# A fused attention and feed-forward block on one core: the first slot's order, and three swaps in every slot

**Profiler page.** One profiled execution on the slowest core, in us unless ns is written; L12 is line 12 of the kernel. 1 busy time (PEld: TensorE's weight loads), 2 busy tenths in 40 slices (PEclk: granted clock), 3 DMA queues, 4 the chain that ended last, 5 costly groups with the idle time before them and its releaser, 6 DMA issues.

```text
span 136.2 us, 3007 instructions
## 1 busy us (share of the span) xinstructions
PE 123.7 (91%) x963; PEld 97.4 (71%) x963; DVE 105.3 (77%) x305; ACT 93.8 (69%) x190; POOL 88.3 (65%) x102
## 2 busy tenths in 40 slices
PE   6979859958999899999999999999999999999950
PEld 2445726838968797879786977698779968896940
DVE  0776994899889996979797779957894679869562
ACT  1456943489488958887887778796879684877340
POOL 4566634376498349866896769865995666457062
PEclk9999986999999999999999999999999999999998
DMA  4935102001502131204120412030022102000202
GB/s 137 257 85 197 54 20 79 5 0 39 153 8 79 32 101 60 82 20 127 49 77 1 159 38 72 13 98 17 0 77 60 63 0 77 24 19 0 84 0 77
DMA packets 12545, 8.65 MB, mean 63 GB/s; under 512 B 2193, under 2 KB 10898, under 8 KB 12530
## 3 DMA queue, kind: packets, MB, share of 16 engines
q1 hardware_dynamic: 10672, 6.80, 16.7%
q10 hardware_dynamic: 1858, 1.66, 4.8%
HBM read 5.36 MB, written 2.11 MB: 55 GB/s over the span
## 4 chain that ended last, share of the span: by engine, by line
PE 45%; issue 17%; POOL 17%; DVE 15%; ACT 2%; POOLq 1%; DVEq 0%; ACTq 0%
PE ps L1032 7%; PE ps L1002 4%; PE ps L870 4%; PE ps L933 4%; POOL Z L333 4%; PE ps L974 3%; PE ps L984 3%; PE ps L994 3%; DVE xa L461 3%; POOL rest L367 3%; POOL xb L353 3%; POOL lqs L344 3%; DVE xk L501 3%; DVE gated L531 2%; PE ps L959 2%
## 5 line engine op out<-in xcount | busy, mean ns | idle before, releaser
L344 POOL TENSOR_TENSOR lqs<-qb,lqs 32x512 fp32r<-32x512 f32 x8 | 10.1, 1267 | 11.6 <-issue 7.8
L1032 PE MATMUL ps<-wo,gated 128*128 128x128 f32 x128 | 15.9, 277 | 0.9 <-DVE gated L531 0.8
L1002 PEld LDWEIGHTS ps<-a,v 128*128 128x128 f32 x128 | 15.4, 192 | 1.0 <-issue 0.4
L1032 PEld LDWEIGHTS ps<-wo,gated 128*128 128x128 f32 x128 | 14.9, 192 | 1.5 <-issue 1.4
L1002 PE MATMUL ps<-a,v 128*128 128x128 f32 x128 | 15.7, 276 | 0.0
L296 POOL TENSOR_TENSOR rstd<-var,mhalf 128x8 f32<-128x8 f32 x7 | 11.6, 1657 | 4.4 <-DVE var L446 4.4
L374 POOL TENSOR_TENSOR rstd<-var,mhalf 128x4 f32<-128x4 f32 x7 | 7.1, 1020 | 10.9 <-DVE var L552 10.9
L753 ACT ACTIVATE v<-ps 128x512 f32<-128x512 f32 x16 | 9.4, 595 | 6.7 <-PE ps L945 6.0
L905 PE MATMUL ps<-xhi,whi 128*128 128x512 f32 x24 | 13.1, 545 | 0.7 <-issue 0.7
L558 DVE SCALAR_TENSOR_TENSOR Y<-o,rstd,rest 128x128 f32<-128x128 f32 x32 | 13.4, 477 | 0.4 <-POOL rstd L422 0.3
L984 PEld LDWEIGHTS ps<-w,xr 128*128 128x128 f32 x64 | 9.3, 209 | 4.4 <-issue 4.4
(11 more groups left out here) (109 smaller groups left out, 336.3 us busy)
## 6 DMA issues: line engine op xcount, KB each, us to landing
X<-in_x SPq DMA_DIRECT2D x7, 256.0 KB, 4.2
Q<-ratio_rows SPq DMA_DIRECT2D x7, 256.0 KB, 3.4
out_y<-Y SPq DMA_DIRECT2D x7, 256.0 KB, 2.2
lqs<-lqs ACTq DMA_DIRECT2D x8, 64.0 KB, 2.1
ratio_rows<-qT SPq DMA_DIRECT2D x28, 0.5 KB
kb<-kl ACTq DMA_DIRECT2D x7, 64.0 KB, 2.0
w<-in_weights SPq DMA_DIRECT2D x1, 320.0 KB, 9.6
w<-in_weights SPq DMA_DIRECT2D x1, 288.0 KB, 3.6
```

The costliest lines, as they stand in the source:

```text
L344: pool.tensor_tensor(lqs[QK:2 * QK, :], qb[0:QK, :], lqs[0:QK, :].bitcast(F32), ALU.subtract).then_inc(lq_ready, 1)
L1002: pe.matmul(p_att[:, c, tile(t)], v[:, t, c * P:(c + 1) * P], a2[:, t, :], start=(t == 0), stop=False, skip_group_check=True)
L1032: last = pe.matmul(bank[:, tile(t)], gated[:, c, tile(t)], wo[:, c, :], start=False, stop=(c == EC - 1), skip_group_check=True)
```

**Starting point.**

| what | value |
|---|---|
| median of 3 runs (lowest, highest) | 138.61 us (138.19, 139.77) |
| profiled execution: time, span of the trace | 138.18 us, 136.2 us |
| mean granted TensorE clock, of full speed | 0.985 |
| granted clock at 15 to 20 us, at 20 to 25 us, at 40 to 125 us | 0.95, 0.71, 1.00 |
| TensorE matmul busy | 123.7 us (91%) |
| DVE, ACT, POOL busy | 105.3, 93.8, 88.3 us (77%, 69%, 65%) |
| scores (L959) of units 0 and 1 start at | 15.57 and 35.82 us |
| scores of the last two units, on the chain of waits, start at | 107.59 and 121.77 us |
| mixing products of unit 1, at full clock: L974 x2, L984 x8 | 1.02 and 1.05 us |

**Reference program.**

```python
xn = _layernorm(x)
# attention branch
h = _ln(xn, ln1_w, ln1_b)
qk = _silu(h @ Wqk.T + bqk); v = _silu(h @ Wv.T + bv)          # 32 and 256 wide
quad_q, lin_q, quad_k, lin_k = map(_rope, heads of (qk * gamma + beta))
attn = relu(quad_q @ quad_k.T / 64 + bias) ** 2                 # groups of 64 rows
quad_out = attn @ vg                                            # vg: v in groups
lin_kv = sum over the sequence of lin_k.T @ v / 256;  lin_out = lin_q @ lin_kv
out = _silu(h @ Wg.T + bg) * (quad_out + lin_out)
a = _ln(out @ Wo.T + bo, ln2_w, ln2_b)
# feed-forward branch, x_prev is xn shifted by one row
xr = mu_r * xn + (1 - mu_r) * x_prev;  xk = mu_k * xn + (1 - mu_k) * x_prev
f = sigmoid(xr @ W_r.T) * (square(relu(xk @ W_k.T)) @ W_v.T)
return x + a + f
```

**Change tried.** Four things are moved. In slot 0, unit 1 is normalised directly behind unit 0 on DVE, statistics of unit 2 and the low part of unit 1 come earlier, the residual of unit 0 comes later on POOL, and the subtraction that centres the output weights goes from DVE to ACT (DVE keeps the sums). In every slot TensorE projects qk of the next unit ahead of the keys-by-values products, with ACT's order following; POOL makes `Z` ahead of `step`; DVE gates ahead of mixing. At the end POOL adds the last unit's residual in one operation in place of two halves.

```diff
@@ -387,8 +387,8 @@
             half_ratios(1)
             ratios(1)
             steps(0)
-            residuals(0)
-            low_queries(0, xb_ready, 1)
+            pool.wait_ge(mix_ready, 2)
+            low_queries(0, step_ready, 1)
 
             for u in range(units):
                 if u:
@@ -396,28 +396,24 @@
                     residuals(u)
                 if u + 2 < units:
                     rstds(u + 2)
-                if u + 1 < units:
-                    steps(u + 1)
-                if u + 2 < units:
                     shifts(u + 2)
                     half_ratios(u + 2)
                 if u + 1 < units:
                     rotary_inputs(u + 1)
+                    steps(u + 1)
                 if u + 2 < units:
                     ratios(u + 2)
                 squares(u)
+                if u == 0:
+                    residuals(0)
+                    pool.wait_ge(xb_ready, 1)
                 if u + 1 < units:
                     low_queries(u + 1, kact_ready, u + 1)
                     rests(u)
 
-            pool.wait_ge(ffn_ready, units)
-            pool.wait_ge(xb_ready, units)
-            pool.wait_ge(y_ready, NT * final)
+            rests(final)
             for h in range(2):
                 half = slice(h * HT, (h + 1) * HT)
-                wide = slice(h * HT * D, (h + 1) * HT * D)
-                pool.tensor_tensor(rest[:, wide], ffn[:, wide], xb[:, half, :].rearrange("p t d -> p (t d)"),
-                                   ALU.add).then_inc(rest_ready, 1)
                 pool.wait_ge(var3_ready, final + h + 1)
                 pool.tensor_tensor(rstd3[:, half], var3[:, half], mhalf[:, 0, half], ALU.pow
                                    ).then_inc(rstd3_ready, 1)
@@ -585,29 +581,21 @@
                 dve.tensor_tensor(pbias[:], vec[:, V_BG:V_BG + EC + 1], p_column,
                                   ALU.add).then_inc(pbias_ready, 1)
 
-            def centre_output():
-
+            def output_means():
                 dve.wait_ge(w_rest_loaded, 16)
-                dve.tensor_scalar(wf[:], w[:, W_F:W_F + D], 0.5, None, ALU.mult).then_inc(wf_ready, 1)
                 dve.tensor_reduce(wo_sum[:], w[:, W_O:W_O + EC * D].rearrange("p (c d) -> p c d", c=EC),
                                   AXIS.X, ALU.add).then_inc(sums_ready, 1)
                 dve.wait_ge(row_loaded, 16)
                 dve.tensor_reduce(bo_sum[:], row[:, R_BO:R_BO + D], AXIS.X, ALU.add).then_inc(sums_ready, 1)
                 dve.wait_ge(sums_ready, 2)
-                dve.tensor_scalar(wo_sum[:], wo_sum[:], 1.0 / D, None, ALU.mult).then_inc(means_ready, 1)
-                dve.tensor_scalar(bo_sum[:], bo_sum[:], 1.0 / D, None, ALU.mult).then_inc(means_ready, 1)
-                dve.wait_ge(means_ready, 2)
-                for c in range(EC):
-                    dve.tensor_scalar(wo[:, c, :], w[:, W_O + c * D:W_O + (c + 1) * D],
-                                      wo_sum[:, c:c + 1], None, ALU.subtract).then_inc(wo_ready, 1)
-                dve.tensor_scalar(bo[:], row[:, R_BO:R_BO + D], bo_sum[:, 0:1], None, ALU.subtract
-                                  ).then_inc(wo_ready, 1)
+                dve.tensor_scalar(wo_sum[:], wo_sum[:], -1.0 / D, None, ALU.mult).then_inc(means_ready, 1)
+                dve.tensor_scalar(bo_sum[:], bo_sum[:], -1.0 / D, None, ALU.mult).then_inc(means_ready, 1)
 
             stats(0)
             variances(0)
             wide_columns()
+            normalize(0)
             split_weights()
-            normalize(0)
             column_biases()
             stats(1)
             low_part(0)
@@ -618,20 +606,20 @@
                               rope[0:2 * QK, :].unsqueeze(1).to_broadcast([2 * QK, NB, SEQ]),
                               ALU.mult).then_inc(Z_ready, 1)
             normalize_mixed()
+            flip_ratios(1)
+            normalize(1)
             transposed_mixed()
-            normalize(1)
-            flip_ratios(1)
+            stats(2)
             mix(0)
 
             for u in range(units):
                 if u == 0:
                     linear_keys(0)
-                    stats(2)
+                    low_part(1)
                     variances(2)
-                    low_part(1)
+                    rescale(1)
+                    output_means()
                     low_kv(0)
-                    rescale(1)
-                    centre_output()
                 else:
                     if u + 2 < units:
                         stats(u + 2)
@@ -644,10 +632,10 @@
                     output(u - 1)
                     low_kv(u)
                 if u + 1 < units:
-                    mix(u + 1)
+                    gate(u)
                     if u + 2 < units:
                         flip_ratios(u + 2)
-                    gate(u)
+                    mix(u + 1)
                     feed_forward(u)
 
             u = final
@@ -676,7 +664,7 @@
                 if t % HT == 0:
                     dve.wait_ge(rstd3_ready, u + t // HT + 1)
                     dve.wait_ge(o1_ready, u + t // HT + 1)
-                    dve.wait_ge(rest_ready, u + t // HT + 1)
+                    dve.wait_ge(rest_ready, u + 1)
                 normalized(u, t)
 
         @block.scalar
@@ -787,6 +775,17 @@
                 for b in range(NB):
                     act.activation(kvs[0:2 * QK, b, :], p_kv[2 * b * QK:2 * (b + 1) * QK, 0:E],
                                    ACT.Identity, scale=1.0 / SEQ).then_inc(kvh_ready, 1)
+
+            def centre_output():
+
+                act.wait_ge(w_rest_loaded, 16)
+                act.activation(wf[:], w[:, W_F:W_F + D], ACT.Identity, scale=0.5).then_inc(wf_ready, 1)
+                act.wait_ge(means_ready, 2)
+                for c in range(EC):
+                    act.activation(wo[:, c, :], w[:, W_O + c * D:W_O + (c + 1) * D], ACT.Identity,
+                                   bias=wo_sum[:, c:c + 1]).then_inc(wo_ready, 1)
+                act.activation(bo[:], row[:, R_BO:R_BO + D], ACT.Identity, bias=bo_sum[:, 0:1]
+                               ).then_inc(wo_ready, 1)
 
             def output_bias(u, banks):
                 act.wait_ge(wo_ready, EC + 1)
@@ -835,9 +834,11 @@
                 scores_square(u)
                 keys_relu(u)
                 sigmoid(u)
-                high_kv(u)
                 if u + 1 < units:
                     silu_qk(u + 1)
+                high_kv(u)
+                if u == 0:
+                    centre_output()
                 if u + 2 < units:
                     normalize(u + 2)
                 output_bias(u, [p_o] if u < final else p_last)
@@ -951,7 +952,9 @@
                     pe.wait_ge(flip_loaded, 16)
                     pe.wait_ge(bias_loaded, 16)
                     pe.wait_ge(setup_pool, 5 + NB)
-                pe.wait_ge(heads_ready, 3 * u + 2)
+                    pe.wait_ge(heads_ready, 1)
+                else:
+                    pe.wait_ge(heads_ready, 3 * u + 2)
                 pe.wait_ge(k_copied, 16 * (u + 1))
                 for t in range(NT):
                     for h in range(HG):
@@ -1052,9 +1055,9 @@
                     transposes(u + 1)
                 mix_keys(u)
                 receptance(u)
-                keys_by_values(u)
                 if u + 1 < units:
                     project_qk(u + 1)
+                keys_by_values(u)
                 quadratic(u)
                 linear(u)
                 if u + 1 < units:
```

**Forecast.** TensorE was taken to bound the kernel wherever the pipeline is full. 138.6 - 5.2 (slot 0) - 0.2 (steady slots) - 0.3 (end) = 132.9 us; forecast 133.2 us, allowing some new small wait, range 131.8 to 135.4.

**Outcome.** Faster: a run takes 7.0% less time than it did.

| | before | after |
|---|---|---|
| median (lowest, highest) | 139.19 us (138.19, 139.81) | 129.67 us (128.61, 129.74) |
| ratio, 95% interval | | 0.9305 (0.9222 to 0.9387) |
| span of the trace | 136.2 us | 127.1 us |

A forecast was written before the change was run, and what follows sets the result against it.

The forecast's parts named there:

- Slot 0, forecast 5.2 us: In slot 0, closing TensorE's waits and keeping its clock up returns 6.1 us, less 0.9 us allowed for ACT: 5.2 us.
- the 6.1 us: Slot 0's excess over a full slot, 20.25 against 14.18 us, attributed to TensorE's waits and products slowed by the clock.
- The 0.9 us set aside for late value biases: Allowance against the slot 0 gain: ACT gets four more operations there and may hand over value biases late.
- The full slots, forecast 0.2 us: Steady slots can give at most their 1.4% of TensorE idle time, of which 0.2 us was counted.
- The two swaps only add slack: In the steady slots, two of the swaps were claimed to add only slack; 0.2 us was counted there altogether.
- The end, forecast 0.3 us: At the end, the single residual sum lets the last two inverse roots follow each other sooner: 0.3 us.
- The case for slower: Without the qk projection's cover, kvs come 0.9 us late in seven slots: 6.3 us lost, 139.5 us; slower had chance 0.03.

**Why the forecast was too cautious.**

The main cause of the measured outcome is slot 0, the stretch from the scores of unit 0 to those of unit 1. It went from 20.25 to 14.64 us, 5.6 of the 9.1 us by which the span shrank, and 4.7 us of this are lost again when unit 1 is normalised late on DVE, with POOL's long sums beside it. The second cause is a loop between the engines that had set the pace of the full slots, which last from one unit's scores to the next: five of them gave 2.6 us. The forecast was 133.2 us and the kernel took 129.67 us; most of the difference is in the full slots.

**Slot 0, forecast 5.2 us: right in mechanism, 0.4 us short.** The forecast said that normalising unit 1 was slow while POOL worked beside it, and that right behind unit 0 it would take 1.1 us. It went from 3.89 to 1.07 us, TensorE's waits of 1.01, 0.52 and 1.71 us vanished, the granted clock at 20 to 25 us rose from 0.71 to 1.00, and the mixing products took 1.10 and 1.05 us instead of 1.85 and 1.92. With the late normalisation and POOL's old order put back in the kernel after, slot 0 took 19.33 us: these two together carry 4.7 us. With the normalisation late but POOL's long sums still held back it took 1.83 us, so POOL's work beside it does set its length. With the first slot rebuilt and no swap, slot 0 took 15.74 us, with a wait of 1.50 us for Z left in it. The forecast expected earlier variances, qk and Z and the centring off DVE to remove that wait; with only gating ahead of mixing added, slot 0 took 14.70 us and the wait was 0.48 us, with neither qk nor Z moved.

The sum for slot 0 was weaker than its result. The waits and the slow products that it names add up to 4.9 us, not to the 6.1 us it takes them for, and the 14.18 us of its full slot is the last one, while the others took 14.01 to 14.69 us. That it came within 0.4 us is in part luck. The 0.9 us set aside for late value biases was 0.18 us; in slot 6, too, the value projection began 0.30 us later than in the other full slots (12.52 against 12.22 us into the slot), behind a DMA issue on ACT of 0.94 instead of 0.51 us, and slot 6 gained only 0.06 us. And 0.45 us came ahead of slot 0, where the scores no longer wait 0.31 us for a copy they do not read; the forecast had no term for it.

**The full slots, forecast 0.2 us: the step that failed.** It said: "The steady slots can give at most their 1.4% of idle time, of which I count 0.2 us; the two swaps there only add slack". They gave 2.63 us in slots 1 to 5, where the sum had 0.2 us for all of them. Two things were wrong. First, the busy share hid time. Whenever TensorE waited for Z, its next weight load waited too, and part of that is shown as busy matmul. In every slot before, this load started 0.11 or 0.12 us after Z's end, also where no idle time is shown (in slot 2 Z ended at 57.85 us and the load started at 57.97). The loads and matmuls of the rotary product, before:

```profile
72.30 0.30 PEld L933 LDWEIGHTS ps<-Z,heads 128*128 128x128 f32 x2 [0.45 <-issue]
```
```profile
72.33 1.10 PE L933 MATMUL ps<-Z,heads 128*128 128x512 f32 x2 [0.28 <-POOL Z L333]
```

and after, where Z had ended 0.88 us before the load, and the load starts 0.12 us ahead of the matmul:

```profile
64.65 0.31 PEld L934 LDWEIGHTS ps<-Z,heads 128*128 128x128 f32 x2
```
```profile
64.77 1.02 PE L934 MATMUL ps<-Z,heads 128*128 128x512 f32 x2
```

On the chain of waits this product takes 1.06 us before (in the slot where no idle time is shown) and 0.86 us after. 0.28 us idle and 0.20 us hidden make 0.48 of the 0.53 us by which 14.34 exceeds 13.81. Even a full share proves nothing: with gating ahead of mixing added to the rebuilt first slot, TensorE was shown busy for 20.00 of 20 us while a slot took 14.01 us. The Trainium skill, "TensorE: Matmul & The Clock Gate", section "Step-by-step: what each phase is for", says that a weight load can be pulled ahead of matmuls still in flight; the trace agrees, with the load behind the wait before and ahead of the matmul after.

Second, TensorE was not the limit there. POOL before, in one full slot:

```profile
65.31 1.02 POOL L374 TENSOR_TENSOR rstd<-var,mhalf 128x4 f32<-128x4 f32 x1 [1.65 <-DVE var L552]
66.31 1.27 POOL L353 TENSOR_TENSOR xb<-X,row 128x512 f32<-128x512 f32 x1
67.54 1.64 POOL L296 TENSOR_TENSOR rstd<-var,mhalf 128x8 f32<-128x8 f32 x1
69.16 1.04 POOL L326 TENSOR_TENSOR step<-xnT 128x512 f32<-128x512 f32 x1
...
70.59 1.59 POOL L333 TENSOR_TENSOR Z<-s,cst 64x512 f32<-64x512 f32 x1
```

The way back to the next inverse root, DVE and then POOL, is:

```profile
75.86 0.69 DVE L539 SCALAR_TENSOR_TENSOR ffn<-rt,ps 128x512 f32<-128x512 f32 x1 [1.50 <-PE ps L1021]
```
```profile
79.65 1.02 POOL L374 TENSOR_TENSOR rstd<-var,mhalf 128x4 f32<-128x4 f32 x1 [1.66 <-DVE var L552]
```

From the first inverse root to the end of Z it is 6.87 us, in which POOL hardly pauses. From there over the rotary product, the projections, the feed-forward product, for which DVE waits 1.50 us, and DVE's statistics, for which POOL waits 1.66 us, to the next inverse root it is 7.47 us: a loop of 14.34 us, which is the slot. This second half is read from the timelines; the profile's chain of waits takes another way there, over POOL's own list, with 3.2 us in it that it puts down to no work. Slots 1 and 2 before ran differently: slot 1 (14.69 us) had a wait of 0.43 us for the gating behind the mixing, and slot 2 (14.01 us) only the hidden part. That the loop set the pace is borne out by a run: gating ahead of mixing, added alone to the rebuilt first slot, shortened it. Z no longer ran beside the mixing and took 1.27 instead of 1.64 us, and the full slots fell from 14.34 to 14.01 us, by 0.33 where Z had lost 0.37. With qk early as well slots 2 to 4 took 13.87 to 13.91, and with Z ahead of step too 13.81. So gating's place carries 0.33 of the 0.53 us, though not by what it computes.

**"The two swaps only add slack" was also wrong of Z.** Z ahead of step, with qk late and mixing still ahead of gating, made the full slots 15.54 us and the kernel 145.64 us. POOL waited 1.38 us for s with step behind Z, and DVE held the gating back behind that step. The change moves qk and gating as well; which of the two makes Z's place harmless was not tried.

**The end, forecast 0.3 us:** 0.35 us, right. The other runs bear it out: the last stretch took 14.50 to 14.57 us in every trace with the residual in two halves, and 14.09 to 14.16 us in every trace with one sum. **The case for slower**, kvs late for the linear products by 0.9 us in each slot, did not occur in the kernel after (with step ahead of Z again it did once, for 0.41 us). DVE after:

```profile
62.95 0.87 DVE L516 SCALAR_TENSOR_TENSOR kvs<-ps,kvs 32x256 fp32r<-32x256 f32 x2 [0.93 <-ACT kvs L776]
```

They end at 63.82 us, 0.39 us ahead of the linear products at 64.21.

What stays open: how the early qk projection and Z's place share the last 0.2 us of a full slot in another order, and what the centring's move to ACT gave by itself. A bound for the second: slot 0 took 19.73 us with the three swaps alone, and 19.33 us with everything changed but the normalisation's place and POOL's order, so where the normalisation is late the centring and the other moves of slot 0 give 0.4 us together.

**What to carry to other kernels.**

A TensorE that is shown 98.6% busy, or even 100%, may still be paced by a loop through the other engines: compare the period of a slot with the sum of TensorE's own work at its best durations, and look for the weight load that starts only after a wait. Follow such a loop once round before judging a swap, and check what waits behind the operation that is moved forward: here Z ahead of step, without the moves of qk and gating, took a kernel from 0.962 to 1.049 of the time before the change. Where the first slot leaves a gap, look for DVE operations that run beside POOL's: here 3.2 us of waits came with 1.7 us more for the products behind them, in part at a granted clock of 0.71.

**What the runs showed of the hardware.**

DVE can be held up by POOL for more than one of POOL's operations. Besides a two-column operation that took 3.43 us, across four of POOL's operations that followed each other closely, instead of the 0.17 us it took in the kernel after, the mixing took 1.99 us in slot 0 of the kernel after, against 0.71 in its full slots, beside two of POOL's operations without a pause between them:

```profile
24.23 1.99 DVE L497 SCALAR_TENSOR_TENSOR xk<-step,vec,xnT 128x512 f32<-128x512 f32 x1
```
```profile
23.39 1.03 POOL L360 TENSOR_TENSOR kact<-kr 128x512 f32<-128x512 f32 x1
24.38 1.28 POOL L353 TENSOR_TENSOR xb<-X,row 128x512 f32<-128x512 f32 x1
```

It ends 0.6 us after POOL's pause begins at 25.66 us. This is not so each time: in the kernel before the same two-column operation took 0.45 us and ended with the `step` beside it, although POOL worked on from 26.01 to 29.81 us with hardly a pause. What decides between the two is not shown. Operations of DVE that read PSUM and SBUF, or take statistics, kept their length beside POOL (in the kernel after, gating took 1.29 us for both halves and the statistics 0.86, each with POOL at work). The other way round Z on POOL took 1.6 instead of 1.27 us beside DVE's mixing. The Trainium skill, "SBUF — State Buffer", section "Who interferes with whom", says that a VectorE operation with two SBUF inputs (beside a GpSimd operation that reads SBUF) or in a two-port mode contends with GpSimd, and that the second to issue waits until the first has finished. The traces agree in that the mixing, with two SBUF inputs, grew and the gating and the statistics did not; the wait of 3.43 us was longer than that rule gives, as it spanned four operations of POOL.
